# A two-layer Perceiver-like block on one core: first weights loaded during the normalisations, normalisation by tiles, latent narrowing in two column halves

**Profile.** The page is one execution under the profiler, slowest core; times in us unless marked ns, Lnnn a source line. Parts: engine busy times, 40 slices in busy tenths (PEclk is TensorE's granted clock), DMA queues, the critical chain, the costliest instruction groups (busy, mean ns, idle before and its releaser), DMA issues. The chain is left out here.

```text
span 2746.1 us, 33873 instructions
## 1 busy us (share of the span) xinstructions
PE 2454.1 (89%) x11932; PEld 1770.3 (64%) x11932; DVE 1777.4 (65%) x3142; ACT 1220.7 (44%) x1632; POOL 1111.3 (40%) x795
## 2 busy tenths in 40 slices
PE   6699999999878699996799999999999999987746
PEld 3467887878763455553477777777777777763414
DVE  3466666667521444442788888888888888841777
ACT  4322222222110122221277777777777777780622
POOL 0111101111100345452376767777666666790002
PEclk9899999999759799998899999999999999997968
DMA  1200000100000899995400000000000000005000
GB/s 58 66 32 31 32 16 32 31 32 29 18 0 8 270 282 294 286 298 137 159 19 28 24 28 27 27 28 27 28 28 28 27 28 28 14 10 191 1 8 16
DMA packets 87685, 186.93 MB, mean 68 GB/s; under 512 B 12963, under 2 KB 32547, under 8 KB 87024
## 3 DMA queue, kind: packets, MB, share of 16 engines
q1 hardware_dynamic: 72864, 158.47, 17.9%
q0 software_dynamic: 14672, 26.50, 4.9%
HBM read 171.82 MB, written 21.50 MB: 70 GB/s over the span
## 5 line engine op out<-in xcount | busy, mean ns | idle before, releaser
L2584 POOL TENSOR_TENSOR lh_acc<-lh_acc,lh_e 128x512 f32<-128x512 f32 x240 | 359.7, 1499 | 284.9 <-ACT lh_e L2471 275.4
L2678 DVE TENSOR_TENSOR lh_lo<-lh_e,lh_hi 128x1024 fp32r<-128x1024 f32 x256 | 445.2, 1739 | 40.5 <-ACT lh_e L2471 40.1
L2587 POOL TENSOR_TENSOR lh_acc<-lh_acc,lh_e 128x512 f32<-128x512 f32 x240 | 376.6, 1569 | 18.8
L2659 DVE TENSOR_REDUCE lh_nmx<-psum 128x1 f32<-128x512 f32 x512 | 334.3, 680 | 74.5 <-PE psum L2281 73.8
L2468 ACT ACTIVATE lh_hi<-psum 128x1024 fp32r<-128x1024 f32 x256 | 262.3, 1025 | 258.8 <-PE psum L2299 258.7
L2462 ACT COPY psum<-lh_mrow 128x1024 f32<-128x1024 f32 x256 | 262.1, 1024 | 5.9
L2471 ACT ACTIVATE lh_e<-psum 128x1024 f32<-128x1024 f32 x256 | 261.2, 1020 | 3.7 <-POOL lh_acc L2587 3.7
L2310 PE MATMUL psum<-lh_hi,la_kv_hl 128*128 128x512 f32 x512 | 243.7, 476 | 0.5 <-ACT lh_cxT L2477 0.5
L2311 PE MATMUL psum<-lh_hi,la_kv_hl 128*128 128x512 f32 x512 | 202.6, 396 | 0.0
L2297 PE MATMUL psum<-lh_qh,la_kvT_hi 128*128 128x512 f32 x512 | 202.6, 396 | 0.0
L2298 PE MATMUL psum<-lh_qh,la_kvT_lo 128*128 128x512 f32 x512 | 201.0, 393 | 0.0
(11 more groups left out here) (371 smaller groups left out, 4896.6 us busy)
## 6 DMA issues: line engine op xcount, KB each, us to landing
moew_gu<-in_L_ffn_gate_up SPq DMA_DIRECT2D x64, 768.0 KB, 8.8
moew_wd<-in_L_ffn_w_down SPq DMA_DIRECT2D x64, 384.0 KB, 21.9
dn_w<-in_L_attn_W_heads SPq DMA_DIRECT2D x16, 1024.0 KB, 5.2
lh_r<-in_L_xattn_Wq SPq DMA_DIRECT2D x16, 512.0 KB, 3.7
lh_r<-in_L_xattn_Wo SPq DMA_DIRECT2D x16, 512.0 KB, 3.7
lh_r<-in_L_xattn_w_kc_q SPq DMA_DIRECT2D x16, 384.0 KB, 3.1
in_raw_all<-in_ctx SPq DMA_DIRECT2D x16, 256.0 KB, 4.7
ffnw_up<-in_L_ffn_up SPq DMA_DIRECT2D x1, 4096.0 KB, 21.9
```

What stands on the lines that cost most here:

```text
L2584: nc.gpsimd.tensor_tensor(a, a, e[n % 2][:, 0, :], ALU.add).then_inc(S["summing"], 1)
L2587: nc.gpsimd.tensor_tensor(a, a, e[n % 2][:, 1, :], ALU.add).then_inc(S["summed"], 1)
L2659: V.tensor_reduce(nmx[:, t, c:c + 1], src[:, :], AX.X, ALU.max, negate=True).then_inc(S["max_done"], 1)
L2678: V.tensor_tensor(lo[n % 2][:, :, :], e[n % 2][:, :, :], hi[n % 2][:, :, :].bitcast(F32), ALU.subtract).then_inc(S["lo_ready"], 1)
```

**Old kernel.**

- median of 3 runs: 2746.2 us (2736.62 to 2746.6)
- profiled execution, its own time: 2747.86 us
- span of the profiled execution: 2746.1 us
- mean granted TensorE clock: 0.931
- PE busy: 2454.1 us (89%)
- DVE / ACT / POOL busy: 1777.4 / 1220.7 / 1111.3 us
- DMA, mean over the span: 68 GB/s

**Task.**

```python
x = x + xattn0(ln(x), ctx)        # 16 heads of 32, causal mask, keys = first 256 context rows
x = x + delta(ln(x))              # gated delta rule, 16 heads of 128
x = x + experts(ln(x))            # 64 experts, top 8
x = x + latent_attention(ln(x), ctx)   # 16 heads, 4096 keys
x = x + attention(ln(x))          # 16 heads of 32, with biases
x = x + ternary_ffn(ln(x))

# latent attention, for head h (64 = R, 384 = query width, 128 = context width):
q   = rope(ln(x) @ Wq[h].T @ w_kc_q[h])      # 384 wide
qt  = q @ W_qr[h] @ W_kr[h].T                # 384 -> 64 -> 128
out = softmax(qt @ rope(ctx).T) @ ctx @ w_kc_kv[h].T @ Wo[h]
```

**Patch.** Four things are done. The first weights of four stages belong to objects made ahead of the normalisation, whose SP program issues their loads. The normalisation takes statistics, power and scaling tile by tile, with one PSUM bank per tile. The narrowing product writes its two heads to two column halves (partitions 0 to 63 and 64 to 127) in turn, so that its copy is 128 x 256 in place of 64 x 512. The absorbing product is split: its first head stands ahead of the scores, its second behind them, and both read their own half of the partitions.

```diff
 def norm_stage(nc, g, tag, eps, transpose=True, prefetch=None):
-        tp = [g.bank[i][:, :].rearrange("p (c n) -> p c n", c=DC) for i in range(2)]
+        tp = [g.bank[i][:, :].rearrange("p (c n) -> p c n", c=DC) for i in range(NT)]
...
-            for t in range(NT):
-                nc.vector.bn_stats(stats[:, t, :], g.x[:, t, :]).then_inc(own, 1)
-            dve.wait_ge(own, NT)
-            for t in range(NT):
-                nc.vector.bn_aggr(mv[:, t, :], stats[:, t, :]).then_inc(own, 1)
...
+            for t in range(NT + 2):
+                if t < NT:
+                    V.bn_stats(stats[:, t, :], g.x[:, t, :]).then_inc(stats_ready, 1)
+                if 1 <= t <= NT:
+                    moments(t - 1)
+                if t >= 2:
+                    normalise(t - 2)
...
-            pool.wait_ge(var_ready, 1)
-            nc.gpsimd.tensor_tensor(rstd[:, :], var[:, :], g.half[:, 0:NT], ALU.pow).then_inc(rstd_ready, 1)
+            for t in range(NT):
+                pool.wait_ge(mv_ready, t + 1)
+                nc.gpsimd.tensor_scalar(var[:, t:t + 1], mv[:, t, 1:2], eps, None, ALU.add).then_inc(var_ready, 1)
+                pool.wait_ge(var_ready, t + 1)
+                nc.gpsimd.tensor_tensor(rstd[:, t:t + 1], var[:, t:t + 1], g.half[:, 0:1], ALU.pow).then_inc(rstd_ready, 1)
...
+class ProjectionWeights:
+    def load(self, sp):
+        if self.kv_dram is not None:
+            for b in range(BATCH):
+                sp.dma_start(self.kvT[:, 0, b * SEQ:(b + 1) * SEQ], self.kv_dram[b, :, 0:SEQ]).then_inc(self.loaded["kv"], 16)
+        for n, buf in (("wk", self.wk), ("wv", self.wv), ("wq", self.wq)):
+            sp.dma_start(buf[:, :, :], self.dram[n].rearrange("(c p) n -> p c n", p=P)).then_inc(self.loaded[n], 16)
...
+class DeltaInputs:
+    def load(self, sp):
+        sp.dma_start(self.wab[:, :, :], dram["L0_attn_W_ab"].rearrange("(c p) n -> p c n", p=P)).then_inc(self.loaded, 16)
...
+        for h in range(2):
+            sp.dma_start(self.w[h][:, :, :], self.heads(h)).then_inc(self.w_loaded[h], 16)
...
+class QueryWeights:
+    def load(self, sp):
+        self.load_wq(sp, 0)
+        self.load_wkc(sp, 0)
...
 def latent_attention_stage(nc, g, dram, weights):
-            qr, lat, spreadm = g.xn[0:R, 0, :], g.xn[:, 1, :], g.xn[:, 3, :]
+            qr, lat, spreadm = g.xn[:, 0, 0:SEQ], g.xn[:, 1, :], g.xn[:, 3, :]
...
-                    for j in range(2):
-                        for c in range(QC):
-                            last = mm(Gb[0:R, j * SEQ:(j + 1) * SEQ], r2[:, j, c * R:(c + 1) * R],
+                    for c in range(QC):
+                        for j in range(2):
+                            last = mm(Gb[j * R:(j + 1) * R, 0:SEQ], r2[:, j, c * R:(c + 1) * R],
                                       qb[c][:, j * SEQ:(j + 1) * SEQ], start=(c == 0), stop=(c == QC - 1))
...
-                def absorb(G):
+                def absorb(G, j):
                     pe.wait_ge(S["qr_done"], G + 1)
-                    for j in range(2):
-                        last = mm(Gb[:, j * SEQ:(j + 1) * SEQ], r2[0:R, j, QC * R:QC * R + DL],
-                                  qr[:, j * SEQ:(j + 1) * SEQ], start=True, stop=True)
-                    last.then_inc(S["qt_ps"], 1)
+                    if j == 1:
+                        pe.wait_ge(S["qt_half"], G + 1)
+                    rows = slice(j * R, (j + 1) * R)
+                    last = mm(Gb[:, j * SEQ:(j + 1) * SEQ], r2[rows, 0, QC * R:QC * R + DL], qr[rows, :],
+                              start=True, stop=True)
+                    last.then_inc(S[("qt_half", "qt_ps")[j]], 1)
...
+                    if ahead and s == ABSORB:
+                        absorb(G + 1, 0)
                     if n + 1 < TOTAL:
                         scores(n + 1)
                     if ahead and s == ABSORB:
-                        absorb(G + 1)
+                        absorb(G + 1, 1)
...
-                    nc.scalar.copy(qr, Gb[0:R, :]).then_inc(S["qr_done"], 1)
+                    nc.scalar.copy(qr, Gb[:, 0:SEQ]).then_inc(S["qr_done"], 1)
...
-        norm_stage(nc, g, "n2", 1e-5)
-        delta_stage(nc, g, dram)
+        with ExitStack() as c2:
+            delta_inputs = DeltaInputs(Mem(nc, c2, "dnw"), dram)
+            norm_stage(nc, g, "n2", 1e-5, prefetch=delta_inputs.load)
+            delta_stage(nc, g, dram, delta_inputs)
...
```

More of the change, by code:

```diff
@@ L117, in norm_stage @@
         rstd = m.sb("rstd", [P, NT])
-        tp = [g.bank[i][:, :].rearrange("p (c n) -> p c n", c=DC) for i in range(2)]
-        own = m.sem("own")
+        tp = [g.bank[i][:, :].rearrange("p (c n) -> p c n", c=DC) for i in range(NT)]
+        stats_ready = m.sem("stats_ready")
+        mv_ready = m.sem("mv_ready")
         var_ready = m.sem("var_ready")
@@ L133, in _, with moments, normalise @@
         def _(dve):
-            c = Links(dve, own)
-            for t in range(NT):
-                nc.vector.bn_stats(stats[:, t, :], g.x[:, t, :]).then_inc(own, 1)
-            dve.wait_ge(own, NT)
-            for t in range(NT):
-                nc.vector.bn_aggr(mv[:, t, :], stats[:, t, :]).then_inc(own, 1)
[L140 to L145, removed]
+            V = nc.vector
+            def moments(t):
+                dve.wait_ge(stats_ready, t + 1)
+                V.bn_aggr(mv[:, t, :], stats[:, t, :]).then_inc(mv_ready, 1)
+            def normalise(t):
+                dve.wait_ge(mv_ready, t + 1)
+                dve.wait_ge(rstd_ready, t + 1)
+                V.tensor_scalar(g.xn[:, t, :], g.x[:, t, :], mv[:, t, 0:1], rstd[:, t:t + 1],
+                                ALU.subtract, ALU.mult).then_inc(xn_ready, 1)
+            for t in range(NT + 2):
[5 more added lines that the diff above has]
+                    normalise(t - 2)
         @block.gpsimd
         def _(pool):
-            pool.wait_ge(var_ready, 1)
-            nc.gpsimd.tensor_tensor(rstd[:, :], var[:, :], g.half[:, 0:NT], ALU.pow).then_inc(rstd_ready, 1)
+            for t in range(NT):
[3 more added lines that the diff above has]
+                nc.gpsimd.tensor_tensor(rstd[:, t:t + 1], var[:, t:t + 1], g.half[:, 0:1], ALU.pow).then_inc(rstd_ready, 1)
         @block.tensor
@@ L156, in _ @@
                 pe.wait_ge(xn_ready, t + 1)
-                if t >= 2:
-                    pe.wait_ge(copied, t - 1)
                 for c in range(DC):
-                    last = nc.tensor.transpose(tp[t % 2][:, c, :], g.xn[:, t, c * P:(c + 1) * P], g.ident[:, :])
+                    last = nc.tensor.transpose(tp[t][:, c, :], g.xn[:, t, c * P:(c + 1) * P], g.ident[:, :])
                 last.then_inc(tp_ready, 1)
@@ L166, in _, with __init__, attention_stage @@
                 act.wait_ge(tp_ready, t + 1)
-                nc.scalar.copy(g.xT[:, :, t * P:(t + 1) * P], tp[t % 2][:, :, :]).then_inc(copied, 1)
-def attention_stage(nc, g, tag, wq, wk, wv, wo, kvT, kv_dram, bias, masked_score, prefetch=None):
+                nc.scalar.copy(g.xT[:, :, t * P:(t + 1) * P], tp[t][:, :, :]).then_inc(copied, 1)
+class ProjectionWeights:
+    def __init__(self, m, wk, wv, wq, kvT=None, kv_dram=None):
+        self.dram = {"wk": wk, "wv": wv, "wq": wq}
+        kc = wk.shape[0] // P
+        self.wk, self.wv = m.sb("wk", [P, kc, D]), m.sb("wv", [P, kc, D])
+        self.wq = m.sb("wq", [P, DC, D])
+        self.kvT, self.kv_dram = kvT, kv_dram
+        self.loaded = {n: m.sem(f"loaded_{n}") for n in ("kv", "wk", "wv", "wq")}
+    def load(self, sp):
[4 more added lines that the diff above has]
+            sp.dma_start(buf[:, :, :], self.dram[n].rearrange("(c p) n -> p c n", p=P)).then_inc(self.loaded[n], 16)
+def attention_stage(nc, g, tag, weights, wo, kvT, kv_dram, bias, masked_score, prefetch=None):
     H, HD = 16, 32
@@ L197, in attention_stage @@
         m = Mem(nc, ctx, tag)
-        wq_sb, wo_sb = m.sb("wq", [P, DC, D]), m.sb("wo", [P, DC, D])
-        wk_sb, wv_sb = m.sb("wk", [P, KC, D]), m.sb("wv", [P, KC, D])
+        wq_sb, wk_sb, wv_sb = weights.wq, weights.wk, weights.wv
+        wo_sb = m.sb("wo", [P, DC, D])
         qT, kT = m.sb("qT", [P, DC, TOK]), m.sb("kT", [P, DC, TOK])
@@ L216, in attention_stage @@
         TOTAL = [bank[6 + i][:, SEQ:2 * SEQ] for i in range(2)]
-        loads = {n: m.sem(f"loaded_{n}") for n in ["kv", "wq", "wk", "wv", "wo", "bias"]}
+        loads = {n: m.sem(f"loaded_{n}") for n in ["wo", "bias"]}
+        loads.update(weights.loaded)
         masks = m.sem("masks")
@@ L231, in _ @@
         def _(sp):
[L232 to L237, removed]
             if bias:
@@ L499, in _, with __init__, heads, delta_stage @@
                     V.tensor_tensor(g.x[:, t, :], g.x[:, t, :], bo[:, :], ALU.add).then_inc(y_added, 1)
-def delta_stage(nc, g, dram):
+class DeltaInputs:
+    H, NS, TAPS = 16, 40, 4
+    def __init__(self, m, dram):
+        H = self.H
+        self.dram = dram
+        self.w = [m.sb(f"w{i}", [P, DC, 4 * P]) for i in range(2)]
```

(105 more changed lines are left out.)

**Estimate beforehand.** Between stages, the normalisation's engine chain and late-issued loads were taken as the bound; inside the latent attention, TensorE's own instructions. Terms: 10 + 17 - 2 + 8 = 33 us off 2746, so 2713 us, range 2700 to 2728.

**After the run.** Change in run time: -0.87%.

| | before | after |
|---|---|---|
| median | 2743.19 us (5 runs, 2736.62 to 2746.6) | 2720.65 us (5 runs, 2714.41 to 2725.15) |
| ratio | | 0.9913, 95% interval 0.9899 to 0.9928 |
| profiled execution, its own time | 2747.86 us | 2714.41 us |
| span of the profiled execution | 2746.1 us | 2712.7 us |
| mean granted TensorE clock | 0.931 | 0.931 |

A forecast was written before the change was run, and what follows sets the result against it.

The forecast's parts named there:

- early loads: At the starts of four stages: loads issued ahead of the normalisation remove waits before first products, 17 us together.
- The latent stage: Latent attention's start: it still waits for rows and tables after its first product, so the loads' gain is 2 us.
- TensorE's 3.8 us then bound the rest: In the normalisation: transposes start after 2.9 us, then TensorE's time sets the remainder; 10 us over six normalisations.
- The narrowing: In the latent groups: column halves overlap, 1.4 us saved less a 0.9 us wait; 8 us over 16 groups.
- The cost of the extra clears: Whole kernel: four more groups of semaphores to clear cost about 2 us back.

**Why the prediction was right, and where its terms were off.**

The prediction was faster, 2713 us, between 2700 and 2728. Measured were 2720.65 us against 2743.19 (ratio 0.9913, interval 0.9899 to 0.9928). The direction and the range held. Of the 33 us that it added up, 22.5 us came, and its terms did not miss alike.

**The main cause is the early loads.** The prediction gave them 17 us. With them alone, normalisation and narrowing left as before, the kernel took 2726.35 us against 2741.34 (0.9937, 0.9912 to 0.9961). With the loads alone put back late in the changed kernel, it took 2731.95 us, 11.3 us above the change (0.9955, 0.9937 to 0.9974). The traces say why: from the end of the normalisation to the first product it was 4.60, 6.81, 4.47 and 5.94 us in the four stages and is now 0.92, 0.76, 0.76 and 0.77 us. In the first attention, the delta stage and the second attention the waits shrank by 3.68, 6.05 and 5.17 us, as forecast (4, 6 and 5), and with the loads put back these stages became longer by 3.8, 6.2 and 5.6 us. Nothing of this came back as a later wait in these three stages: behind the first product TensorE was idle for 11.0 to 11.3, 49.1 to 49.4 and 20.5 to 21.1 us in all seven traces, with early loads and late ones. The latent stage, forecast at 2 us, became 1.16 us longer with the loads put back: its first product starts 3.7 us earlier, but its first narrowing product then waits for weights that are requested only behind the first rows and tables of the stage (14.63 us after the first product, with late loads 11.78 us). With the early loads alone added to the kernel before, the latent part became 3.78 us shorter, but only 1.5 us of that lie ahead of the first weighted sum. All in all 16.1 us by the traces, taking the smaller figure for the latent stage, and 11 to 15 us by the medians, each of them uncertain by 6 to 7 us.

**The failed step is "TensorE's 3.8 us then bound the rest", in the normalisation.** The prediction let the first transposes start 2.9 us after the first statistics; they start after 3.04. That nearness is luck: two statistics and not three stand ahead of the first power, and the power took 0.57 us and not 1.03, but an addition of 0.22 us and the first scaling of 0.55 us were not in the sum. And it let the transposes run through from there, and so came to 1.9 us for each of five normalisations and 1.2 us for the sixth, 10 us in all. In the change the third and fourth tile arrive late. VectorE takes its instructions in order, so the fourth statistics stand behind a scaling that waits 0.42 us for GpSimd, and GpSimd gets its last inputs late (0.34 us idle before the third tile's addition). The transposes stop in the middle, and a normalisation ends after 8.35 to 8.40 us, where before it took 8.91 to 9.29 us. The sixth, without transposes, became 0.42 us longer (6.57 in place of 6.15 us). Together 3.7 us, not 10.

With the statistics moved ahead of all scalings and nothing else changed, the five ended after 7.54 to 7.64 us and the sixth after 5.77 us: 0.7 to 0.8 us of the miss in each is that order. In the five, the transposes then ran in one piece, and what is left against the forecast (9.3 less 1.9, about 7.4 us) is some 0.2 us. In the sixth 0.8 us is left against the forecast's 4.95 us, and there GpSimd ran from the first addition (1.46 us) to the last power (5.12 us) with no pause above 0.1 us. So what is left there goes with the power itself: 1.03 us for four columns at once before, but 0.57 to 0.81 us for each single column now, with an addition of 0.22 us (in one place 0.42) in front. The Trainium skill, "GPSIMD Engine Reference", section "Elementwise — side-by-side cycle accounting", lists a dispatch and a join of eight cores among the costs of one instruction, beside the cost per element; the trace agrees that a part does not shrink with the size, since a quarter of the columns costs over half the time. In the time of the whole kernel, these 3.7 us cannot be seen: with the old normalisation put back it took 2714.09 us (0.9911, 0.9878 to 0.9944), no more than the change. A normalisation worth 10 us would have given 0.9956, which lies outside.

**The narrowing was right as a mechanism and too large as a term.** The prediction had the twelve instructions at 1.4 us in place of 2.80; they took 1.52. So the two column groups do overlap. The Trainium skill, "TensorEngine Tiling (Array Packing)", section "Key Properties", says that tiles run loads and products in parallel, and the trace agrees (1.52 us).

Per group the forecast was 1.4 us saved less 0.9 us of new waiting for the copy behind ScalarE's seeding, 0.5 us net. Measured are 1.28 us saved and a wait of only 0.48 to 0.65 us; but the absorbing products, split in two, take 1.40 us in place of 1.13, a cost of 0.27 us that the prediction left out. So the net came out near 0.5 us partly by luck: 0.37 to 0.53 us in 14 groups. The prediction counted 0.5 us for all 16 groups, 8 us. The first group stands ahead of the loop, and the one at the entrance of the loop is 0.68 us longer in the trace of the change, where its granted clock was 0.56 against 0.76 before; the sum is 5.2 us. With narrowing and absorbing put back alone, the latent part was 5.1 us longer; with the old normalisation on both sides the same difference was 3.75 us. In the time of the whole kernel this is only 2.1 us between medians (0.9929, 0.9905 to 0.9954, against 0.9913), within the uncertainty.

**The cost of the extra clears** was put at 2 us. VectorE's idle time before the first statistics, over the five normalisations after the first, is 9.19 us before and 10.36 us after: 1.2 us, as far as this idle time shows it. The prediction gave no row for its 2 us.

The local terms of the traces add up to 16.1 + 3.7 + 5.2 - 1.2 = 23.8 us, against 22.5 us by the medians and 24 us by the ratio. The profiled executions lie 33.4 us apart, and the 9.6 us beyond belong to no part of the change. The experts' part, bound by transfers at 267 and then 272 GB/s, differs by 7.35 us, of which the normalisation explains 0.9; over seven kernels it took 392 to 399 us. Behind its first product the delta stage is 2.9 us shorter and the second attention 2.2 us longer with the same instructions; over the seven traces these two stretches scatter by 7 and 5 us. TensorE's idle time in them is the same within 0.6 us, so what scatters is its busy time for the same products: 711.9 to 719.4 us in the delta stage at mean granted clocks of 0.91 to 0.90, and 97.8 to 102.6 us in the second attention at 0.99 to 0.94, the longer the lower the clock. What moves the clock from one execution to the next, and what makes the experts' part scatter, was not tried.

**What to carry to other kernels.**

A wait at a stage boundary that the trace puts down to a transfer comes back nearly in full when the request moves ahead of the boundary, unless another transfer of the same stage is what the stage needs next; so look at the second wait before counting the first. When a chain is cut into tiles, write down the order of each in-order engine: an early tile's dependent step placed ahead of a later tile's independent one delays every engine behind it. And where parts of a program scatter by several microseconds, judge a small change by the local interval that it touches and not by the difference of two spans; an engine's idle time repeats where its busy time moves with the granted clock.

**What the runs showed of the hardware.**

- Products in different column halves overlap nearly fully: twelve instructions, alternating between two halves, took 1.52 us where they took 2.80 us in one half.
- A power of one column on GpSimd took 0.57 to 0.81 us, four columns at once 1.03 us.
- The same 4228 products of the delta stage kept TensorE busy for 719.4 us at a mean granted clock of 0.90 and for 711.9 us at 0.91.
- The same expert code took 392 to 399 us in seven traces, with transfers at 267 to 272 GB/s in the two whose rows are shown.
